# Combine written out step by step, with its shift matmuls in groups of three on 32 rows

## The diff under test

- Of the maximum, `mcm` holds three equal copies of 32 columns in place of one and zeros; the transposed `mcT` then has three equal groups of 32 rows. Only rows 0 to 31 are read in the combine.
- The combine's shift matmuls take 32 rows in place of 96 and are issued for three chunks in a row, ahead of the other nine matmuls of the three chunks. The logits have six banks in place of four; `dps` and `tps` share one.
- All ten turns of the combine are written out, with constants in place of registers.
- The sums over the slots (`dps`) come ahead of the transposes of the result. In the last step with logits, all logits come first, and the last sums stand ahead of the last weighing in place of behind it.
- The experts' biases are loaded to 128 partitions and added by VectorE as it copies `sums` to `yt`; 16 matmuls with `e_rows` and `eb` go.

```diff
-                sp.dma_start(eb[:, :], exp_b).then_inc(ew_in, 16)
-                sp.dma_start(e_rows[:, :, :], c_expert).then_inc(ew_in, 16)
+                by_place = exp_b.rearrange("(c i) h -> i c h", i=4)
+                for i in range(4):
+                    sp.dma_start(eb[32 * i:32 * i + 32, :, :], by_place[i].unsqueeze(0)
+                                 .broadcast_to([32, NCH, D])).then_inc(eb_in, 16)
...
-                        dve.tensor_tensor(mcm[:, t % 2, 0:SLOTS], mc2[:, :], mc[:, t, :],
-                                          ALU.max).then_inc(mcm_ready, 1)
+                        dve.tensor_tensor(
+                            mcm[:, t % 2, :].rearrange("p (r s) -> p r s", r=3),
+                            mc2[:, :].unsqueeze(1).broadcast_to([128, 3, SLOTS]),
+                            mc[:, t, :].unsqueeze(1).broadcast_to([128, 3, SLOTS]),
+                            ALU.max).then_inc(mcm_ready, 1)
...
-                    dve.tensor_copy(yt[:, 4 * g:4 * g + 4, :].rearrange("p i h -> p (i h)"),
-                                    sums[:, 512 * (g % 2):512 * (g % 2) + 512]
-                                    ).then_inc(d_y_ready, 1)
+                    dve.tensor_tensor(yt[:, 4 * g:4 * g + 4, :],
+                                      sums[:, 512 * (g % 2):512 * (g % 2) + 512].rearrange(
+                                          "p (i h) -> p i h", i=4), eb[:, 4 * g:4 * g + 4, :],
+                                      ALU.add).then_inc(d_y_ready, 1)
...
-                        pe.matmul(sums[:, at], e_rows[:, c, :], eb[:, :], start=True, stop=False,
-                                  skip_group_check=True)
                         for n in range(4):
                             ins = pe.matmul(sums[32 * n:32 * n + 32, at],
                                             thT[:, g % 2, i, 32 * n:32 * n + 32],
-                                            ew[:, 4 * c + n, :], start=False, stop=True,
+                                            ew[:, 4 * c + n, :], start=True, stop=True,
...
-                    def logits(c):
-                        wait(pe, exp_done, NCH * q + c - 3)
-                        bank = lg[:, c % 4, :]
-                        w = slice(128 * c, 128 * c + 128)
-                        pe.matmul(bank, shift[:, :], mcT[:, at], start=True, stop=False)
-                        pe.matmul(bank, phT_h[:, w], xT2h[:, at], start=False, stop=False)
-                        pe.matmul(bank, phT_h[:, w], xT2l[:, at], start=False, stop=False)
-                        pe.matmul(bank, phT_l[:, w], xT2h[:, at], start=False,
-                                  stop=True).then_inc(lg_done, 1)
+                    def logits(group):
+                        for r, c in enumerate(group):
+                            n = NCH * q + c
+                            wait(pe, exp_done, n - BANKS + 1)
+                            rows = slice(0, SLOTS)
+                            pe.matmul(lg[:, n % BANKS, :], shift[rows, :], mcT[rows, at],
+                                      start=True, stop=False)
+                        for c in group:
+                            bank = lg[:, (NCH * q + c) % BANKS, :]
+                            w = slice(128 * c, 128 * c + 128)
+                            pe.matmul(bank, phT_h[:, w], xT2h[:, at], start=False, stop=False)
+                            pe.matmul(bank, phT_h[:, w], xT2l[:, at], start=False, stop=False)
+                            pe.matmul(bank, phT_l[:, w], xT2h[:, at], start=False,
+                                      stop=True).then_inc(lg_done, 1)
...
                     if make:
-                        logits(0)
-                        logits(1)
+                        logits(GROUPED[0])
+                    if use and q < STEPS:
+                        sums(q - 1)
+                    if make:
+                        logits(GROUPED[1])
+                        logits(GROUPED[2])
+                    if make and last:
+                        for group in GROUPED[3:]:
+                            logits(group)
                     if end:
-                        wait(pe, yT_ready, q - 1)
-                        wait(pe, res_ready, q - 2)
+                        pe.wait_ge(yT_ready, q - 1)
+                        if use:
+                            pe.wait_ge(rden_ready, q)
                         for i in range(4):
                             ins = pe.transpose(tps[:, 128 * i:128 * i + 128],
                                                yT[:, 128 * i:128 * i + 128], ident[:, :])
                         ins.then_inc(t_ps, 1)
-                    if use:
-                        wait(pe, sum_ready, q)
-                        wait(pe, scaled, 4 * (q - 1))
-                        pe.matmul(dps[:, :], same[:, :], esum[:, :], start=True,
-                                  stop=True).then_inc(den_ps, 1)
-                    if make:
-                        for c in range(2, 10):
-                            logits(c)
                     for j in range(4):
                         if use:
-                            wait(pe, scaled, 4 * (q - 1) + j + 1)
...
+                            weigh(j)
+
+
+                        if last and j == 2:
+                            sums(q)
+                        if make and not last and j < 3:
+                            logits(GROUPED[3 + j])
```

More of the change, by code:

```diff
@@ L188, in attention_and_dispatch @@
         ew = later("ew", [128, EXPERTS, D])
-        eb = later("eb", [EXPERTS, D])
-        e_rows = later("e_rows", [EXPERTS, NCH, 128])
+        eb = later("eb", [128, NCH, D])
         rawc = later("rawc", [ROWS, 128])
@@ L264, in attention_and_dispatch @@
                                          sem("tables_in"))
+        eb_in = sem("eb_in")
         late_filled = sem("late_filled")
@@ L524, in _ @@
                 pool.wait_ge(xT2l_ready, BATCH)
-                pool.memset(mcm[:, :, SLOTS:], 0.0).then_inc(late_filled, 1)
                 pool.memset(power_d[:, :], -0.5).then_inc(late_filled, 1)
-                pool.wait_ge(late_filled, 2)
+                pool.wait_ge(late_filled, 1)
                 for u in range(len(WITH), TILE_STEPS):
@@ L802, in tile @@
                         wait(dve, mc_ps, t - 1)
-                        if t == 0:
-                            dve.wait_ge(late_filled, 1)
-                        dve.tensor_tensor(mcm[:, t % 2, 0:SLOTS], mc2[:, :], mc[:, t, :],
-                                          ALU.max).then_inc(mcm_ready, 1)
+                        dve.tensor_tensor(
[3 more added lines that the diff above has]
+                            ALU.max).then_inc(mcm_ready, 1)
                     if u == 2 * TILES + 1:
@@ L963, in _ @@
                 slot_moments(1)
+                dve.wait_ge(eb_in, 64)
                 for g in range(4):
                     dve.wait_ge(d_y_ps, g + 1)
-                    dve.tensor_copy(yt[:, 4 * g:4 * g + 4, :].rearrange("p i h -> p (i h)"),
-                                    sums[:, 512 * (g % 2):512 * (g % 2) + 512]
-                                    ).then_inc(d_y_ready, 1)
+                    dve.tensor_tensor(yt[:, 4 * g:4 * g + 4, :],
+                                      sums[:, 512 * (g % 2):512 * (g % 2) + 512].rearrange(
+                                          "p (i h) -> p i h", i=4), eb[:, 4 * g:4 * g + 4, :],
+                                      ALU.add).then_inc(d_y_ready, 1)
             @block.tensor
@@ L1243, in _ @@
                     tile(u)
-                pe.wait_ge(ew_in, 48)
+                pe.wait_ge(ew_in, 16)
                 pe.wait_ge(mcT_ready, TILES)
@@ L1298, in combine @@
             "p (a i d) -> p a i d", a=2, i=4)
-        lg = pb("lg_c", [128, 4, CHUNK])
+        BANKS = 6
+        lg = pb("lg_c", [128, BANKS, CHUNK])
+        yps = pb("yps", [128, CHUNK])
         dps = pb("dps", [128, CHUNK])
-        yps = pb("yps", [128, CHUNK])
-        tps = pb("tps", [128, CHUNK])
+        tps = dps
+        GROUPED = [range(c, min(c + 3, NCH)) for c in range(0, NCH, 3)]
         lg_done, exp_done, sum_ready, den_ps = (sem("c_lg"), sem("c_exp"), sem("c_sum"),
@@ L1309, in combine, with steps @@
         stored = [sem("stored0"), sem("stored1")]
-        c_add, c_rec = sem("c_chain_add"), sem("c_chain_rec")
+        added, rden_ready = sem("c_added"), sem("c_rden")
         out_v = out.rearrange("b (i p) d -> p (b i) d", p=128)
[L1313 to L1324, removed]
+        def steps(step):
+            for q in range(STEPS + 2):
+                step(q, q % 2, q < STEPS, 1 <= q <= STEPS, q >= 2)
         with nc.Block() as block:
@@ L1328, in _, with step @@
             def _(sp):
-                def step(pair, par, make, use, end):
-                    q = 2 * pair + par
+                def step(q, par, make, use, end):
                     if end:
-                        wait(sp, res_ready, q - 1)
```

(84 more changed lines are left out.)

## What the kernel has to compute

```python
logits = (einsum('tzd,ed->tze', x, phi_w) + phi_b).reshape(t, z, n, p)   # 64 experts x 32 slots
D = softmax(logits, axis=3)                    # dispatch: over the slots of an expert
C = softmax(logits, axis=2)                    # combine: over the experts of a slot
X = clip(einsum('tznp,tzd->npd', D, x), -33000.0, 65000.0)
X = tanh(layernorm(X))
Y = einsum('npd,ndH->npH', X, expert_w) + expert_b[:, None, :]
out = x + einsum('tznp,npH->tzH', C, Y)
```

## Where the time went without the edit

| | |
|---|---|
| median of three runs | 962.83 us (962.63 to 967.91) |
| profiled execution | 965.05 us, its span 963.2 us |
| PE busy | 865.6 us, 90% of the span |
| PEld busy | 616.9 us, 64% |
| DVE busy | 758.4 us, 79% |
| ACT busy | 427.9 us, 44% |
| POOL busy | 416.0 us, 43% |
| expert matmuls | about 691 to 707 us |
| combine | 708 us to the end |

### One profiled run, no edit

One profiled execution on the slowest core, in us unless ns is written; L12 is line 12 of the kernel. 1 busy time (PEld: TensorE's weight loads), 2 busy tenths in 40 slices (PEclk: granted clock), 3 DMA queues, 4 the chain that ended last, 5 costly groups with the idle time before them and its releaser, 6 DMA issues. The chain is left out here.

```text
span 963.2 us, 17776 instructions
## 1 busy us (share of the span) xinstructions
PE 865.6 (90%) x6400; PEld 616.9 (64%) x6400; DVE 758.4 (79%) x1165; ACT 427.9 (44%) x878; POOL 416.0 (43%) x409
## 2 busy tenths in 40 slices
PE   3787888888888888789999999999899999999987
PEld 2676777777777777556566666666566665666643
DVE  5476788888888887567999999999538677977774
ACT  3345666666666665553333333343334332333310
POOL 3566777777777776523555545545400000000000
PEclk9999999999999999998999999999989999999998
DMA  5345544444444444410160000000000000000000
GB/s 160 110 136 167 141 137 141 141 139 142 143 138 140 139 141 137 136 50 1 38 165 1 0 1 1 1 1 0 1 1 0 1 12 11 12 12 0 11 11 22
DMA packets 49036, 65.93 MB, mean 68 GB/s; under 512 B 6713, under 2 KB 37849, under 8 KB 48761
## 3 DMA queue, kind: packets, MB, share of 16 engines
q1 hardware_dynamic: 48058, 64.59, 23.1%
q10 hardware_dynamic: 896, 0.26, 0.1%
HBM read 41.62 MB, written 23.07 MB: 67 GB/s over the span
## 5 line engine op out<-in xcount | busy, mean ns | idle before, releaser
L448 POOL TENSOR_TENSOR e<-e,rden_d 128x1024 f32<-128x1024 f32 x64 | 122.6, 1916 | 121.1 <-DVE rden_d L776 121.1
L587 ACT ACTIVATE pt<-score 128x768 f32<-128x768 f32 x128 | 103.5, 809 | 114.6 <-PE score L1081 103.8
L841 DVE TENSOR_REDUCE mx<-score 128x6 f16<-128x768 f32 x128 | 122.7, 959 | 23.4 <-PE score L1097 22.6
L1351 ACT ACTIVATE ec<-lg_c 128x512 f32<-128x512 f32 x128 | 76.8, 600 | 130.3 <-PE lg_c L1417 130.3
L858 DVE TENSOR_TENSOR prod<-sums,rope 128x512 f32<-128x512 f32 x128 | 87.9, 686 | 51.9 <-PE sums L1066 50.1
L1444 PE MATMUL yps<-ec,yt 128*128 128x512 f32 x256 | 117.5, 605 | 5.8 <-DVE ec L1375 5.8
L1029 PE MATMUL sums<-e,xn 128*128 128x512 f32 x256 | 121.1, 595 | 1.1 <-DVE raw L812 0.8
L570 ACT ACTIVATE e<-score 128x1024 f32<-128x1024 f32 x64 | 65.5, 1024 | 100.3 <-PE score L1014 100.3
L465 POOL TENSOR_SCALAR_AFFINE_SELECT pt<-pt 128x512 f32<-128x512 f32 x128 | 81.4, 637 | 57.0 <-ACT pt L587 57.0
L482 POOL TENSOR_TENSOR rl<-rot,rh 128x512 f16<-128x512 f32 x64 | 74.3, 1161 | 43.1 <-DMA rope_d<-rl 34.2
L1093 PE MATMUL score<-mask,identb 128*128 128x256 bf16 x256 | 71.8, 280 | 22.9 <-DVE mx L841 21.0
(11 more groups left out here) (176 smaller groups left out, 1894.6 us busy)
## 6 DMA issues: line engine op xcount, KB each, us to landing
ks<-rope_d SPq DMA_DIRECT2D x96, 128.0 KB
qs<-rope_d SPq DMA_DIRECT2D x96, 128.0 KB
rope_d<-rh SPq DMA_DIRECT2D x64, 128.0 KB
rope_d<-rl SPq DMA_DIRECT2D x64, 128.0 KB
ks<-content_d SPq DMA_DIRECT2D x96, 32.0 KB
qs<-content_d SPq DMA_DIRECT2D x96, 32.0 KB
content_d<-ch SPq DMA_DIRECT2D x16, 128.0 KB, 4.2
content_d<-cl SPq DMA_DIRECT2D x16, 128.0 KB, 6.0
```

The lines of the kernel that those rows point to most:

```text
L448: pool.tensor_tensor(w, w, rden_d[:, u % 2, :].unsqueeze(2) .broadcast_to([128, HALF_E, SLOTS]), ALU.mult).then_inc(scaled, 1)
L587: act.activation(pt[:, (u // 2) % 2, at:at + 2, :], score[:, 0:2, 0:384], ACT.Exp, scale=SCALE).then_inc(exp_done, 1)
L841: dve.tensor_reduce(mx[:, half, :, at:at + 3:2].rearrange("p b e -> p e b"), score[:, 2:4, 0:384].rearrange("p e (b t) -> p e b t", b=3), ...
```

## On the chip

New time over old: 1.0123, so slower.

The changed kernel takes 977.88 us (median of 4 runs, 977.17 to 978.97); the kernel before takes 964.68 us beside it. The ratio is 1.0123, 95% interval 1.007 to 1.0175: slower by 1.2%, 13.2 us, with 969 forecast. The profiled execution after has a span of 976.4 us, 13.2 us more than before.

The account below looks back on a forecast made before the run. TensorE's time per step was taken to bound the combine. Terms: 16 + 2 - 5 - 5 = 8 us more, less a little for hidden waits, giving 969 us; 8 times in 10 between 954 and 979.

Parts of the forecast that it names:

- The main cause: Combine: TensorE loses time going from 128-row matmuls to few rows and back, 48 x 0.34 = 16 us more.
- The price: Combine: going to few rows and back costs 0.15 + 0.19 = 0.34 us, read from one trace place with two-pass matmuls.
- A shift on 32 rows saves nothing by itself: Combine: a 32-row shift streams the same 512 columns; three from the same rows should run one after the other.
- VectorE's wider maximum: VectorE-bound stage: maximum going from 128x32 to 128x96 adds about 0.07 us in each of 32 tiles, 2 us.
- The expert stage without its bias products: Expert stage: loses 16 bias products of 0.48 us, of which 5 us count, because tanh then paces it.
- The earlier last sums: Combine's end: shorter 5.78 us wait before the last weighing, and 32 passes perhaps at full clock, 5 us less together.
- less a little for waits that the longer logits hide: Combine: longer logits hide some waits, taking a little off the 8 us more, to 969 us.

## Review

### Why the prediction was right, and where its sum was too small

**Direction and cause were right, the size was not.** I had forecast 6 us more (962.83 to 969), with 954 to 979 as the range and "within 1%" as the likeliest outcome (0.48, against 0.40 for slower by over 1%). The kernel became 13.2 us, 1.2%, slower: about twice the forecast, near the upper end of the range, and in the class that I held for the second likeliest.

**The main cause was named.** The kernel is slower because TensorE pays 0.39 us whenever it goes from matmuls on 128 rows to the shifts on 32 rows and back, in each of 48 groups: 18.5 us. With the shifts on 96 rows again and everything else of the change kept, the kernel went from 1.0123 to 0.9941 of the time before, 17.6 us less. That the two agree so well is partly luck: without the drains a wait for VectorE comes out (six full steps gave back 9.8 of the 13.9 us that their drains cost), and other parts, the clock at the start of the combine among them, made up for it. That the cause is the change of shape is shown by the stretches themselves: from weighing to weighing, with three chunks between, 6.60 us became 6.20. With each shift alone before its products, 16 goings per step in place of 6, a step grew by 3.98 us at full clock, 0.40 for each. The Trainium skill says the same on its page "TensorEngine Tiling (Array Packing)", section "Key Properties": "Changing tiling mode (not just tile) drains the TensorE". The trace agrees: the weight load for the other shape starts only when the matmul before it has ended, where a load for the same shape is fetched ahead. A shift on 96 rows showed no such gap among 128-row matmuls.

**The price came out 15% above the one I took.** I priced it at 0.34 us, from one place in attention where a two-pass float32 matmul on one row stands between matmuls on 128. I called it the only one; the trace before has four, and two of the others (404.04 and 410.90 us) give 0.28 by the same reckoning. The combine's matmuls take one pass, and there it measured 0.38 to 0.40: 18.5 us in place of 16.

**A shift on 32 rows saves nothing by itself: right.** Three of them from the same rows ran one after the other: the product behind them began 0.90 us after the first, three times 0.23 us and a drain. Taken from three different groups of rows they ran side by side (0.44 us), and the kernel went from 1.0123 to 0.9975 of the time before. The Trainium skill, "TensorE: Matmul & The Clock Gate", section "Why this matters for your kernels", says that small matmuls must sit in distinct groups of rows to run at once; the trace agrees. Taking all from rows 0 to 31 left the price without the gain. Even the gain hardly covers the price: a group of three chunks takes 3.16 us as changed, 2.76 with 96 rows and 2.72 from three groups of rows (weighing to weighing 6.60, 6.20 and 6.16 us, less 3.44 for the weighing). And the sixth group, a single chunk, gains nothing: the step took 30.73 us from three groups of rows and 30.52 with 96 rows.

**VectorE's wider maximum: right by its records,** 248 ns in place of 180, 32 times, 2.2 us. The start of the expert stage came 2.3 us later in the two profiles, but it varies from 684 to 688 us between the runs, and in two runs that keep the wider maximum (the shifts on 96 rows, and each shift alone) it began at 684.9 and 685.3, before the 685.8 of the kernel before. So no run shows that the total paid for it.

**The expert stage without its bias products: nearly right,** 4.3 us for the 5 that I counted. Tanh paces it, as forecast. Done alone on the kernel before, this part brought the kernel to 0.9961 of its time, 3.8 us less.

**The earlier last sums: right, a little better than forecast.** I had counted 5 us "together" for the shorter wait and the kept clock; the last stretch, from the seventh sums over the slots to the end, gained 6.2 us, as what is left of its 5.2 when the chunk that moved out of it (0.9) and its five groups' drains (1.9) are reckoned in. No run changed this part alone. The wait for scaling before the last weighing fell from 5.78 to 1.00 us, and the 32 passes behind it from 16.88 to 14.0 us.

**The step that failed: "less a little for waits that the longer logits hide".** My terms summed to 8 us, which is 970.8 us from 962.83, and I took almost 2 off. There was nothing to take off: in the kernel before the weighings waited 5.8 us in all, 5.78 of it before the last one, so the first weighing of a full step did not wait. The wait is one that the change itself makes: six chunks and the transposes now stand between the sums and the weighing, where eight chunks stood. With the shifts on 96 rows it came out (0.51 us of idle time), and the step took 30.52 us in place of 29.86 before. In the changed kernel the drains fill the same time, so it is neither cost nor gain.

**The term that was missing: the half clock at the start of the combine.** It lasted 3.7 us into the combine before and about 10.7 us after, which cost about 2.9 us more: from the first shift to the first sums over the slots it took 6.5 us more, and 2.7 of them are the drains of 7 groups and 0.9 a chunk that moved into this stretch. Half of the 7.0 us more at half clock would be 3.5. I had thought of the clock only at the end. So 18.5 + 2.2 - 4.3 - 6.2 + 2.9 = 13.1 us, against 13.2 measured; as 6.2 and 2.9 are remainders of the same total, this closes by its making and proves nothing. The 8.9 us between 969 and 977.9 are then 5.1 us of terms, the almost 2 us taken off, and 1.9 us by which the median of the kernel before came out higher in the comparison.

### What to carry to other kernels

Going to 32 rows among matmuls on 128 costs a drain on the way in and one on the way out, about 0.39 us here, for one such matmul as for three; padding the rows with zeros to 96 showed no such cost here. Use few rows only for several matmuls that lie on different groups of rows, and count: three side by side won 0.04 us over three padded ones, and one by itself lost 0.39. And when sums are moved nearer to their consumer, add up the chain between the two (sums, reciprocal, first scaling: about 7.4 us here) against the work left to cover it.

### What the runs showed of the hardware that I had not expected

The time until the clock is full again differed with the shape of the combine's matmuls. In all of these profiles the combine starts at half clock. With shifts on 96 rows it was full after 3.5 to 3.8 us; with three shifts side by side after 4.5; with three in a row on the same rows after 10.7; with a shift and its drains in every chunk after 45 us. In these stretches TensorE counts as busy in the profile nearly throughout. Each of these is one profile, and the last can't belong to the shape alone: one of that kernel's four runs took 1003.94 us at a mean clock of 0.995 and can't have had it, the others 1022.8 to 1024.4 at 0.962 to 0.972. No run changed the clock alone, so why it stays low is open.
